# Slot rows subtracted on GpSimd, one lower part a step later, and feed-forward constants loaded last

### Which function is being tuned?

```python
def layer(x, attn_bias):                       # attn_bias is adj
    q = split_heads(x @ wq + bq)
    k = split_heads(x @ wk + bk)
    v = split_heads(x @ wv + bv)
    scores = jnp.einsum('bhqd,bhkd->bhqk', q, k) * scaling + attn_bias[:, None, :, :]
    ctx = jnp.einsum('bhij,bhjd->bhid', softmax(scores), v)
    ctx = ctx.transpose(0, 2, 1, 3).reshape(b, n, d)
    x = _rmsnorm(x + ctx @ wo + bo, alpha1, gamma1)
    ff = silu(x @ w1 + b1) @ w2 + b2
    return _rmsnorm(x + ff, alpha2, gamma2)
x = _layernorm(x + layer(x, adj))
```

### What does the change do?

Three things are changed. The low part of the slot rows is subtracted by GpSimd, which does not read the PSUM bank here: ScalarE writes the sums a second time, unrounded, into rows of h_rows, and GpSimd subtracts the rounded ones from them. The low part of the second batch's last Q tile is made, and its spare rows moved, at step 19 instead of 18. The loads of b2, gamma2, alpha2 and the first batch's x for the feed-forward, at steps 33 and 39 before, all go to step 41, behind the issue of the last weight piece.

```diff
--- before.py
+++ after.py
@@ -98,7 +98,7 @@
 STEP = {work: steps[-1] for work, steps in SPREAD.items()}
 
 
-LO_AT = {work: s + (work[0] in "KQSGW") for work, s in STEP.items()}
+LO_AT = {work: s + (2 if work == ("Q", TILES - 1, 1) else work[0] in "KQSGW") for work, s in STEP.items()}
 FREE_AT = {work: s + (0.5 if work[0] == "C" else 1) for work, s in LO_AT.items()}
 SQUARE_AT = [STEP["W", tt, 0] + 1 for tt in range(QT)]
 
@@ -209,7 +209,7 @@
         bias_turned, bias_ready = sem("bias_turned"), sem("bias_ready")
         moved = [sem(f"moved{b}") for b in range(B)]
         h_scaled, warm_zeros_ready = sem("h_scaled"), sem("warm_zeros_ready")
-        slots_copied, slots_turned, slots_hi, slots_lo = sem("slots_copied"), sem("slots_turned"), sem("slots_hi"), sem("slots_lo")
+        slots_copied, slots_turned, slots_hi, slots_summed, slots_lo = sem("slots_copied"), sem("slots_turned"), sem("slots_hi"), sem("slots_summed"), sem("slots_lo")
         x_loaded = [[sem(f"x_loaded{b}_{c}") for c in range(DC)] for b in range(B)]
         x_res_loaded = sem("x_res_loaded")
         adj_q_loaded = [sem(f"adj_q_loaded{i}") for i in range(QT)]
@@ -311,6 +311,7 @@
 
         q_hi, q_lo, k_hi, k_lo = q_parts[:, 0], q_parts[:, 1], k_parts[:, 0], k_parts[:, 1]
         slot_rows = xTh[0:2 * SLOTS, 0:2, :]
+        slot_sums = h_rows[0:2 * SLOTS, 1].rearrange("p t d -> p (t d)")[:, 0:N]
 
         MOVES = {i: [(to, n, HALF * h + DH + 1 + sum(m for _, m in runs[:k]))
                      for h in range(2) for runs in [lent_runs(SLOTS + SPARE * (2 * i + h), SPARE)] for k, (to, n) in enumerate(runs)]
@@ -339,7 +340,7 @@
 
         def read_out(kind, i, b):
 
-            return {"K": (qk_lo, qk_count("K", i, b)), "Q": (qk_lo, qk_count("Q", i, b)), "V": (v_copied, KC * b + i + 1), "S": (slots_lo, b + 1),
+            return {"K": (qk_lo, qk_count("K", i, b)), "Q": (qk_lo, qk_count("Q", i, b)), "V": (v_copied, KC * b + i + 1), "S": (slots_summed, b + 1),
                     "C": (max_copied, 2 * (group(b, i) + 1)), "N": (normed, group(b, i) + 1), "G": (ctx_lo, DC * b + i + 1),
                     "W": (squared, QT * b + i + 1), "T": (hT_lo, DC * b + i + 1)}[kind]
 
@@ -446,13 +447,13 @@
                     if s == STEP_OF[last] + 1:
                         sp.wait_ge(scores_read, 2 * (AT_UNIT[last] + 1))
                         load_adj_k(1, i)
-                if s == FF_FIRST + 1:
+                if s == max(W_SPLIT) - LOAD_AHEAD:
                     sp.wait_ge(ctx_done, KC * PAIRS * B)
-                    for dst, src in ((b2_b, b2), (alpha2_b, alpha2), (gamma2_b, gamma2)):
-                        sp.dma_start(dst[:], src.rearrange("(o n) -> o n", o=1).broadcast_to([P, D])).then_inc(ff_consts_loaded, 16)
-                if s == STEP["G", DC - 1, B - 1] + 2:
+                    sp.dma_start(b2_b[:], b2.rearrange("(o n) -> o n", o=1).broadcast_to([P, D])).then_inc(ff_consts_loaded, 16)
                     sp.wait_ge(gather_done, DC * B)
                     sp.dma_start(x_ff[0][:], rows(x, 0)).then_inc(ff_x_loaded, 16)
+                    for dst, src in ((gamma2_b, gamma2), (alpha2_b, alpha2)):
+                        sp.dma_start(dst[:], src.rearrange("(o n) -> o n", o=1).broadcast_to([P, D])).then_inc(ff_consts_loaded, 16)
 
             sp.wait_ge(res_ready, QT * B)
             sp.wait_ge(ff_x_loaded, 16)
@@ -502,6 +503,11 @@
             v_all = STEP["V", KC - 1, 1]
             for s in range(FIRST, LAST):
                 for b in range(B):
+                    if s == STEP["S", 0, b] + 1:
+                        pool.wait_ge(slots_hi, b + 1)
+                        pool.wait_ge(slots_summed, b + 1)
+                        pool.tensor_tensor(slot_rows[:, 1, :], slot_sums, slot_rows[:, 0, :].bitcast(F32), ALU.subtract)\
+                            .then_inc(slots_lo, 1)
                     for i in range(KC):
                         if s == STEP["V", i, b]:
                             bias_values(b, i)
@@ -637,6 +643,8 @@
                         act.wait_ge(slots_turned, b + 1)
                         act.activation(slot_rows[:, 0, :], bank[0:2 * SLOTS, :], ACT.Identity, bias=qk_bias[0:2 * SLOTS, 2 * TILES:])\
                             .then_inc(slots_hi, 1)
+                        act.activation(slot_sums, bank[0:2 * SLOTS, :], ACT.Identity, bias=qk_bias[0:2 * SLOTS, 2 * TILES:])\
+                            .then_inc(slots_summed, 1)
                     if kind == "C":
                         g = group(b, i)
                         act.wait_ge(max_done, g + 1)
@@ -825,10 +833,6 @@
                         dve.wait_ge(qk_hi, qk_count(kind, i, b))
                         dve.scalar_tensor_tensor(lo[:, i, :], bank[:], qk_bias[:, at:at + 1], hi[:, i, :].bitcast(F32),
                                                  ALU.add, ALU.subtract).then_inc(qk_lo, 1)
-                    if kind == "S":
-                        dve.wait_ge(slots_hi, b + 1)
-                        dve.scalar_tensor_tensor(slot_rows[:, 1, :], bank[0:2 * SLOTS, :], qk_bias[0:2 * SLOTS, 2 * TILES:],
-                                                 slot_rows[:, 0, :].bitcast(F32), ALU.add, ALU.subtract).then_inc(slots_lo, 1)
                     if kind == "N":
                         normalise(b, i, bank)
                     if kind == "G":
```

### What did one profiled run look like?

One profiled execution on the slowest core, in us unless ns is written; L12 is line 12 of the kernel. 1 busy time (PEld: TensorE's weight loads), 2 busy tenths in 40 slices (PEclk: granted clock), 3 DMA queues, 4 the chain that ended last, 5 costly groups with the idle time before them and its releaser, 6 DMA issues.

```text
span 251.5 us, 3694 instructions; the slowest of 8 cores (250.4 to 251.5 us)
## 1 busy us (share of the span) xinstructions
PE 242.7 (96%) x1293; PEld 181.3 (72%) x1293; DVE 186.2 (74%) x410; ACT 122.2 (49%) x235; POOL 73.9 (29%) x95
## 2 busy tenths in 40 slices
PE   8999999999999999999999999999999999999990
PEld 8667745665555664665545887899999888899990
DVE  4499687779868989979994895887666688517554
ACT  4543497546374756658697636533121134331111
POOL 3000364701010036244724610006943320066000
PEclk9999999999999999999999999999999999999997
DMA  6999410241332294222004374820300000000100
GB/s 132 274 319 256 103 31 4 10 136 24 91 104 61 61 173 102 60 64 64 0 4 126 114 129 163 246 72 8 120 31 31 34 1 31 0 3 22 40 31 31
DMA packets 14274, 20.79 MB, mean 83 GB/s; under 512 B 1454, under 2 KB 10160, under 8 KB 14256
## 3 DMA queue, kind: packets, MB, share of 16 engines
q1 hardware_dynamic: 13628, 18.39, 26.9%
q0 software_dynamic: 624, 2.17, 4.4%
q10 hardware_dynamic: 4, 0.00, 0.0%
HBM read 17.38 MB, written 1.57 MB: 75 GB/s over the span
## 4 chain that ended last, share of the span: by engine, by line
PE 83%; DVE 8%; DMA 5%; ACT 1%; issue 1%; SPq 1%; DVEq 0%; ACTq 0%
PE fill_ps L955 23%; PE score_ps L1050 14%; PE fill_ps L1118 12%; PE ctx_ps L1064 11%; PE score_ps L955 10%; PE ctx_ps L1118 7%; DMA h_rows<-in_L_gnn_wk_dram 3%; DMA raw_ff<-in_L_gnn_w_dram 2%; DVE probs L816 1%; PE fill_ps L1021 1%; DVE score_ps L806 1%; DVE actl L854 1%; PE fill_ps L1027 1%; DVE acth L852 1%; PE fill_ps L1014 1%
## 5 line engine op out<-in xcount | busy, mean ns | idle before, releaser
L668 ACT ACTIVATE probs<-probs 128x512 f32<-128x512 f32 x64 | 38.7, 630 | 27.9 <-DVE probs L816 27.6
L806 DVE CUSTOM_DVE_ANT_0 score_ps<-score_ps,adj_q 128x512 f32<-128x512 f32 x64 | 42.9, 711 | 10.8 <-PE score_ps L1050 10.5
L816 DVE TENSOR_TENSOR probs<-score_ps,adj_k 128x512 f32<-128x512 f32 x64 | 41.0, 681 | 0.7 <-PE score_ps L1050 0.7
L1064 PE MATMUL ctx_ps<-probs,values 128*64 128x512 f32 x128 | 31.1, 606 | 0.0
L1050 PE MATMUL score_ps<-q_parts,k_parts 49*128 49x512 f32 x192 | 28.9, 406 | 0.5 <-DVE probs L816 0.4
L480 POOL TENSOR_TENSOR values<-values,gamma_b 128x384 f32<-128x384 f32 x8 | 8.1, 1018 | 69.1 <-ACT values L634 69.1
L1050 PEld LDWEIGHTS score_ps<-q_parts,k_parts 49*128 49x128 f32 x192 | 16.8, 185 | 6.8 <-DVE probs L816 3.8
L1118 PE MATMUL fill_ps<-w2h,acth 128*128 128x384 f32 x60 | 20.1, 335 | 0.0
L1118 PE MATMUL fill_ps<-w2h,actl 128*128 128x384 f32 x60 | 20.1, 334 | 0.0
L1118 PE MATMUL fill_ps<-w2l,acth 128*128 128x384 f32 x60 | 20.0, 334 | 0.0
L955 PE MATMUL score_ps<-xTh,w1h 128*128 128x512 f32 x48 | 19.0, 396 | 0.0
(11 more groups left out here) (173 smaller groups left out, 537.3 us busy)
## 6 DMA issues: line engine op xcount, KB each, us to landing
raw_ff<-in_L_gnn_w_dram SPq DMA_DIRECT2D x12, 384.0 KB, 3.8
adj_q<-in_adj_dram SPq DMA_DIRECT2D x8, 256.0 KB, 6.0
adj_k<-in_adjT_dram SPq DMA_DIRECT2D x8, 256.0 KB, 9.1
x_in<-in_xT_dram SPq DMA_DIRECT2D x6, 256.0 KB, 8.8
x_res<-in_x_dram POOLq DMA_DIRECT2D x2, 768.0 KB, 6.6
out_dram<-h_rows SPq DMA_DIRECT2D x8, 192.0 KB, 1.9
ctx_rows<-in_x_dram SPq DMA_DIRECT2D x1, 768.0 KB, 6.5
x_res<-in_x_dram SPq DMA_DIRECT2D x1, 768.0 KB, 4.5
```

Source lines behind the costliest of these rows:

```text
L668: act.activation(probs[:, slot, h, :], probs[:, slot, h, :], ACT.Exp).then_inc(exp_done, 1)
L806: dve.tensor_tensor_reduce(out=score_ps[u % 2][h][:], in0=score_ps[u % 2][h][:], in1=adj_q[:, i, :], scale=-1.0, scalar=BIG, op0=ALU.add, ...
L816: dve.tensor_tensor(probs[:, x_no % PROB_SLOTS, h, :], score_ps[u % 2][h][:], adj_k[:, i, :], ALU.add)\
L1064: last = pe.matmul(ctx_ps[HALF * h:HALF * (h + 1), :], values[:, b, kc, HEADS[pair][h], :], probs[:, x_no % PROB_SLOTS, h, :], start=(kc = ...
```

### What were the times without the change?

| | |
|---|---|
| time, median of 2 runs | 253.88 us (253.6 to 254.16) |
| the profiled execution: time, span of its slowest core | 253.36 us, 251.5 us |
| spans of the 8 cores | 250.4 to 251.5 us |
| TensorE busy | 242.7 us (96%) |
| VectorE busy | 186.2 us (74%) |
| ScalarE busy | 122.2 us (49%) |
| GpSimd busy | 73.9 us (29%) |
| chain that ended last | 83% TensorE, 8% VectorE, 5% DMA, 1% ScalarE |
| granted TensorE clock | 0.995 of full speed on the core shown |
| raw_ff loads (weight pieces), issue to landing | 3.8 us median, 5.3 at most |

### What happened to the run time?

New time over old: 1.0249, so slower.

| | before | after |
|---|---|---|
| median time | 253.81 us (10 runs) | 260.21 us (11 runs) |
| ratio after / before | | 1.0249, 95% interval 1.0226 to 1.0271 |
| profiled execution: time, span of its slowest core | 253.36 us, 251.5 us | 261.46 us, 259.7 us |
| spans of the 8 cores | 250.4 to 251.5 us | 254.6 to 259.7 us |

The change makes the kernel 2.5% slower: 6.4 us by the medians, where 0.9 us were forecast. The two profiled executions lie 8.1 us apart, 1.7 more than the medians. (Some executions, of any kernel here, have one die at a much lower clock; the ratios leave them out, medians and ranges of single kernels may not.)

What follows compares the result with a forecast made beforehand. TensorE was taken to bound the kernel, busy for 242.7 of 251.5 us. The sum was 253.9 + 1.6 (wait at the first slot rows) - 0.7 (two idle gaps closed) = 254.8 us, range 253.3 to 256.1.

Steps and rivals of the forecast that it cites:

- GpSimd's own queue makes the subtraction late: First slot rows: GpSimd finishes the wol subtraction and issues two loads, 43.94 to 48.58 us, before its own subtraction.
- its 1.3 us too: First slot rows: GpSimd's own subtraction takes some 1.3 us, as long as one of 512 columns, ending at 49.9.
- TensorE has no slack there: First slot rows: nothing swallows the standstill, since the chain of waits runs on TensorE from 31.9 to 92.9 us.
- TensorE's wait for the first moved rows: Moves land at 52.8 us at the earliest, TensorE wants them at 51.52: 1.3 us, perhaps 2 with collision, 1.6 taken.
- the collision with x_res: First slot rows: the moves meet GpSimd's 768 KB load of x_res, lifting TensorE's standstill from 1.3 to perhaps 2 us.
- undisturbed moves were seen as landed: First slot rows before the change: the second move's packets were through by 47.7 us, 2.9 us after the subtraction's end.
- fits in its gaps: ScalarE: the extra activation, 0.7 us twice, fits in that engine's gaps.
- The gain of 0.7 us: TensorE: closing two idle gaps, 0.40 us at 99.47 behind VectorE and 0.30 us at 154.38 behind a weight piece.
- The late constants and x did no harm: Constants and x, issued after the last piece at about 163 us, land long before GpSimd adds them at about 176.

### Why the forecast's direction was right and its size wrong

The main cause of the measured loss: the first slot rows (the 12 rows of Q and K that two DMA moves bring to their places) are now subtracted by GpSimd about 6 us later than VectorE did it, and so their moves run at the same time as the 768 KB load of x_res. TensorE waits for them 2.7 to 4.4 us, on the eight cores, in the middle of a stretch where it never waited before, and then works at half its clock for some microseconds more. With VectorE subtracting again and the rest of the change kept, the kernel took 0.997 times the time before instead of 1.025. With GpSimd still subtracting and x_res's load issued about 11 us later, it took 1.006 times; with GpSimd's other load (b1c, a bias of 6 KB) moved as well, 1.001 times.

Point by point:

- **That GpSimd's own queue makes the subtraction late was right, and its 1.3 us too** (measured 1.27).
- **That TensorE has no slack there was right.** The wait appears in full: with x_res out of the way TensorE waits 1.4 us on every core, and on the seven that keep their clock the work from the first turn of slot rows to the down projection takes 131.2 us, where it took 129.9 to 130.1 before on the six cores that had no gap behind a weight piece.
- **The step that failed is the size of TensorE's wait for the first moved rows: "for 1.3 us, with the collision perhaps 2; I take 1.6".** On the slowest core it was 4.3 us. The landing came 5.5 us after the subtraction's end, where undisturbed moves take 3.3, so 2.2 us of it are the collision with x_res, for which the forecast allowed 0.3 to 0.7. That is the mis-sized term. With both of GpSimd's loads put just behind the subtraction it was no better (4.4 to 7.3 us from the subtraction's end to the landing, ratio 1.022): being under way together is enough. The other 2.2 us of the wait are 0.9 above the forecast's 1.3: 0.4 because undisturbed moves were seen as landed 3.3 us after the subtraction and not when their packets ended, 2.9 us after, and 0.5 from the next point.
- **That the extra ScalarE activation "fits in its gaps" was wrong by half a microsecond.** It takes 0.66 us just ahead of the V copy that GpSimd waits for before it starts on wol, and so pushes GpSimd's whole list, the subtraction included, 0.5 to 0.6 us back.
- **A term was missing: the clock.** After the wait the slowest core's granted clock was 0.50 from 58 to 62 us, which is the 1.2 GHz level, and 0.65 on average in the 2 us on either side. This cost 2.8 us, nearly two thirds of the wait again, so wait and clock together made 7.1 us on that core, where the forecast had 1.6. When TensorE was given 18 matmuls to do meanwhile, 22 of 32 core spans kept the full clock; their median is 1.3 us below the median span of the changed kernel, and 3.4 below that of the other 10. The Trainium skill (TensorE: Matmul & The Clock Gate, Part 1) says that an idle TensorE drops from 2.4 to 1.2 GHz and that a busy one gets 2.4 GHz again. The trace agrees on both levels and on the order of events (1.00, a wait of 4.3 us, 0.50, then work and 1.00). But with the added matmuls one core of the profiled execution fell to 0.50 with no idle time in TensorE's records, so idle time that these records show is not the only way there.
- **A second thing was missing: eight cores.** In the profiled execution the waits differ from core to core by 1.7 us, and the time is that of the slowest core. The kernel before has a spread too: between its fastest and slowest core 1.6 us in the median of 15 executions on one chip and 2.5 in that of 11 on another, against 3.5 in the changed kernel. So only part of it is new.
- **The gain of 0.7 us didn't come.** It was to come from two idle gaps of TensorE, 0.40 us behind VectorE and 0.30 us behind a late weight piece. With VectorE subtracting again and the other two parts of the change kept, the kernel takes 0.997 times the time before, with an interval (0.993 to 1.001) that holds 1. The gap behind VectorE stayed at 0.40 us on every core. The other one did close, but before only two of the eight cores had it, the slowest among them, so there was nothing in it for the other six. On the slowest core the down projection began 0.4 us sooner, counted from a common mark. The stretch behind it then became 0.6 us longer there, with a wait of 0.34 us for an activation in the second batch's up projection. Only the same two cores show that, and with x_res's load moved out of the way and the constants as late as here none of the eight does, so the late loads alone do not cause it. What does, no run here shows.
- **The late constants and x did no harm**, as forecast: they were issued from 171 us on, and GpSimd first added one of them at 184.6 without waiting.

### What carries over to other kernels?

When work moves to another engine, read that engine's list up to the point where it will stand, and also what its DMA issues will then be doing to the transfers that follow the work: a move of some tens of KB that is needed at once should not be under way together with a load of hundreds of KB that is not needed for another 50 us. The large load has to be issued clearly later, by a step number or a wait; putting it just behind in program order is not enough. Price a new TensorE wait of some microseconds at well above its length (here 4.3 us of waiting cost 7.1), because of the clock, and look at the waits and gaps of all cores, not only of the one in the page.

### What did the runs show of the hardware?

- With no large load beside them, two 24 KB moves landed 3.3 us after the subtraction's end, on every core. Beside a 768 KB load issued 0.34 us behind the second move they landed 4.4 to 7.3 us after it on the eight cores of one execution: the delay differs by 2.9 us from core to core with the same program. At which point on the way the load holds the moves up, no run here shows.
- A wait of 1.4 us, on every core, was followed by a lower clock on one core of eight, which it cost 1.5 us. In the changed kernel waits of 2.7 to 4.4 us were followed by a lower clock on all eight. But the length of the wait does not settle it: with both loads just behind the subtraction, one core waited 1.9 us and fell to 0.50, and another waited 2.65 us and kept 1.00 throughout.
- With 18 matmuls put into the wait, the granted clock of one core went to 0.50 from 56 to 60 us though TensorE was busy in every stretch from 50 on. What tells such a core from its seven neighbours, no run here shows.
